# Embedding lookup and MLP on one core: late gathers split two and two between first and last step, and an extra TensorE pass over its loop

## The edit

Tables A7 and A8 are gathered both for step 0 and for the last step, and A5 and A6 are read in every step. The gathered rows get a buffer of their own. For A7 and A8 the split into hi and lo in step 0 subtracts straight from SBUF, without ScalarE's copy to PSUM. VectorE's two fills move ahead of these two tables. TensorE's loop gets an outer loop of two runs: in run 0 only step 0 enters the body, and all guarded parts of it are jumped over; in run 1 everything is executed. The gram products are issued in two halves with a guard each.

```diff
-FIRST_LATE, LAST_LATE = 0, 4
+FIRST_LATE, LAST_LATE = 2, 2
...
-        staged = [sb(f"staged{i}", [P, MAX_BLOCKS, D]) for i in range(STAGES)]
-        late_emb = staged[STAGES - 1][:, 0:PAIR * LAST_GATHERED, :].rearrange("p (m s) d -> p m s d", s=PAIR)
+        staged = [sb(f"staged{i}", [ROWS_PER_BLOCK, MAX_BLOCKS, D]) for i in range(STAGES)]
+        late_emb = sb("late_emb", [P, LAST_GATHERED, PAIR, D])
...
-                        pool.wait_ge(s_oh, made(0, NOH - 1))
+                        pool.wait_ge(s_fill, filled(0, ("A", NOH - 1)))
...
-            def gram(step, slot):
-                pe.wait_ge(s_free, copied(step, ("A", NOH - 1) if slot == 0 else ("T", 1, GROUPS - 1)))
-                pe.wait_ge(s_bot_in, step * PAIR + slot + 1)
-
-                pe.wait_ge(s_gT, step * PAIR + slot + 1)
-                for q in range(QUAD):
+            def gram(step, slot, half):
+                if half == 0:
+                    wait_for_features(step, slot)
+                for q in range(half * QUAD // 2, (half + 1) * QUAD // 2):
                     for s in range(P // QUAD):
                         e = embT[:, slot, s * QUAD + q, 0:N_FEAT]
                         last = pe.matmul(gram_ps[s * QUAD:s * QUAD + N_FEAT, q, 0:N_FEAT], e, e, start=True, stop=True)
-                last.then_inc(s_gram, 1)
+                if half == 1:
+                    last.then_inc(s_gram, 1)
...
-            pe.wait_ge(s_ident, 1)
-            with pe.Fori(0, STEPS) as step:
-                read_table(step, 0)
...
-                gram(step, 1)
-                h2_products(step, 0)
+            with pe.Fori(0, 2) as run, pe.Fori(0, STEPS) as step, pe.If(step <= run * STEPS):
+                with pe.If(run != 0):
+                    pe.wait_ge(s_ident, 1)
+                    read_table(step, 0)
...
+                    for j in range(GROUPS):
+                        transpose_group(step, 0, j)
+                        table_or_late(step, 3 + j)
+                    table_or_late(step, 8)
+                with pe.If(run != 0):
+                    transpose_group(step, 1, 0)
+                    transpose_group(step, 1, 1)
+                    gram(step, 0, 0)
+                with pe.If(run != 0):
+                    gram(step, 0, 1)
+                with pe.If(run != 0):
+                    transpose_group(step, 1, 2)
+                    with pe.If(step != 0):
+                        h2_products(step - 1, 1)
+                    pe.wait_ge(s_w, 16 * 6)
+                    transpose_pairs(step, 0)
+                    transpose_group(step, 1, 3)
+                    h1_begin(step, 0)
+                    h1_next(step, 0, 2)
+                    transpose_group(step, 1, 4)
+                    h1_next(step, 0, 3)
+                with pe.If(run != 0):
+                    gram(step, 1, 0)
+                with pe.If(run != 0):
+                    gram(step, 1, 1)
+                with pe.If(run != 0):
+                    h2_products(step, 0)
...
+                if m in late_tables(0):
+                    return
...
+                if m in late_tables(0):
+                    dve.wait_ge(s_hi, m + 1)
+                    nc.vector.tensor_tensor(out=table_lo[:, OH_AT[m]:OH_AT[m] + OH_BLOCKS[m], :],
+                                            in0=staged[m % STAGES][0:ROWS_PER_BLOCK, 0:OH_BLOCKS[m], :],
+                                            in1=table_hi[:, OH_AT[m]:OH_AT[m] + OH_BLOCKS[m], :].bitcast(fp32),
+                                            op=ALU.subtract).then_inc(s_oh, 1)
+                    return
...
-            dve.wait_ge(s_oh, made(0, NOH - 1))
-            nc.vector.memset(gram_ps[:, :, :], 0.0).then_inc(s_gT, 1)
-            nc.vector.memset(h2_sb[:, :, :], 0.0).then_inc(s_h2, 1)
+                if m == late_tables(0).start - 1:
+
+                    dve.wait_ge(s_oh, made(0, m))
+                    nc.vector.memset(gram_ps[:, :, :], 0.0).then_inc(s_gT, 1)
+                    nc.vector.memset(h2_sb[:, :, :], 0.0).then_inc(s_h2, 1)
```

More of the change, by code:

```diff
@@ L347, in transpose_group, with wait_for_features @@
                 last.then_inc(s_fill, 1)
-            def gram(step, slot):
+            def gram(step, slot, half):
+                if half == 0:
+                    wait_for_features(step, slot)
+                for q in range(half * QUAD // 2, (half + 1) * QUAD // 2):
+                    for s in range(P // QUAD):
+                        e = embT[:, slot, s * QUAD + q, 0:N_FEAT]
+                        last = pe.matmul(gram_ps[s * QUAD:s * QUAD + N_FEAT, q, 0:N_FEAT], e, e, start=True, stop=True)
+                if half == 1:
+                    last.then_inc(s_gram, 1)
+            def wait_for_features(step, slot):
                 pe.wait_ge(s_free, copied(step, ("A", NOH - 1) if slot == 0 else ("T", 1, GROUPS - 1)))
@@ L353, in gram @@
                 pe.wait_ge(s_gT, step * PAIR + slot + 1)
-                for q in range(QUAD):
-                    for s in range(P // QUAD):
-                        e = embT[:, slot, s * QUAD + q, 0:N_FEAT]
-                        last = pe.matmul(gram_ps[s * QUAD:s * QUAD + N_FEAT, q, 0:N_FEAT], e, e, start=True, stop=True)
-                last.then_inc(s_gram, 1)
             def transpose_pairs(step, slot):
@@ new lines, in _ @@
+            with pe.Fori(0, 2) as run, pe.Fori(0, STEPS) as step, pe.If(step <= run * STEPS):
[3 more added lines that the diff above has]
+                    with pe.If(step != 0):
+                        transpose_pairs(step - 1, 1)
+                    read_table(step, 1)
+                    with pe.If(step != 0):
+                        h1_begin(step - 1, 1)
+                        h1_end(step - 1, 1)
+                    read_table(step, 2)
+                    for j in range(GROUPS):
[10 more added lines that the diff above has]
+                    transpose_group(step, 1, 2)
+                    with pe.If(step != 0):
+                        h2_products(step - 1, 1)
[12 more added lines that the diff above has]
+                    h2_products(step, 0)
```

## The computation

```python
# ids: (2048, 26); tbl_0 .. tbl_25: 1,000 to 125,000 rows x 128, float32
e = jnp.stack([tbl_0[ids[:, 0]], tbl_1[ids[:, 1]], ..., tbl_25[ids[:, 25]]], axis=1)
all_emb = jnp.concatenate([bottom[:, None, :], e], axis=1)      # (2048, 27, 128)
gram = jnp.einsum('bfd,bgd->bfg', all_emb, all_emb)
z = gram[:, _TRIU_I, _TRIU_J]                                   # (2048, 351)
h = jnp.concatenate([z, bottom], axis=1)
h = jnp.maximum(h @ W_top1 + b_top1, 0.0)                       # 512
h = jnp.maximum(h @ W_top2 + b_top2, 0.0)                       # 256
y = h @ W_top3                                                  # (2048, 1)
```

## The kernel as it stood

| what | before |
| --- | --- |
| median of 3 runs (lowest to highest) | 377.5 us (377.38 to 378.49) |
| profiled execution: its own time, its span | 380.99 us, 379.2 us |
| TensorE matmul busy | 341.1 us (90%) |
| GpSimd busy | 265.2 us (70%) |
| VectorE busy | 220.4 us (58%) |
| ScalarE busy | 158.9 us (42%) |
| chain that ended last: TensorE, ScalarE, VectorE, DMA, issue | 76%, 8%, 7%, 4%, 4% |

### Its profile

How to read it: one execution, slowest core, us unless ns; L and a number is a source line. 1 busy time by engine, 2 the same in 40 slices (tenths; PEclk the granted TensorE clock), 3 DMA queues, 4 the chain that set the end, 5 groups by cost and what they waited for, 6 DMA issues and landing times.

```text
span 379.2 us, 14136 instructions
## 1 busy us (share of the span) xinstructions
PE 341.1 (90%) x6313; PEld 318.3 (84%) x6313; DVE 220.4 (58%) x151; ACT 158.9 (42%) x305; POOL 265.2 (70%) x286
## 2 busy tenths in 40 slices
PE   0677658999999998999999999999999999999996
PEld 0677648899889997899889997899988998899785
DVE  3799760369437694358644694476852695464121
ACT  2679523134333344234441444334442443424732
POOL 6777777777777777777777777777777777777100
PEclk9989987899999999999999999999999999999999
DMA  6999952233331342224322343313422222222000
GB/s 167 251 233 235 283 166 79 52 89 96 91 76 48 104 104 70 76 59 107 106 61 69 83 106 83 74 54 106 103 63 76 84 68 55 55 55 60 17 0 3
DMA packets 24375, 35.72 MB, mean 94 GB/s; under 512 B 6612, under 2 KB 18276, under 8 KB 24360
## 3 DMA queue, kind: packets, MB, share of 16 engines
q0 software_dynamic: 8960, 18.37, 19.1%
q1 hardware_dynamic: 15400, 17.18, 17.9%
HBM read 35.51 MB, written 0.01 MB: 94 GB/s over the span
## 4 chain that ended last, share of the span: by engine, by line
PE 76%; ACT 8%; DVE 7%; DMA 4%; issue 4%; SPq 0%; DVEq 0%
PE ring L312 34%; PE gram_ps L357 14%; PE mlp_ps L373 12%; PE ring L346 5%; PE mlp_ps L402 5%; DMA staged<-tbl 4%; PE mlp_ps L369 4%; DVE onehot L546 4%; ACT embT L454 3%; PE ring L365 2%; DVE gramT L570 2%; ACT table_hi L476 1%; ACT gram_ps L482 1%; ACT pairs L462 1%; DVE table_lo L559 1%
## 5 line engine op out<-in xcount | busy, mean ns | idle before, releaser
L284 POOL DMA_INDIRECT emb<-tbl,ids_sb x272 | 257.0, 945 | 84.0 <-issue 78.3
L546 DVE TENSOR_TENSOR onehot<-oh_ids_sb,row_ids_ps 125x2560 fp32r<-125x2560 int32 (+1 forms) x68 | 176.2, 2600 | 43.2 <-PE ring L312 36.9
L312 PE MATMUL ring<-onehot,table_hi 125*128 125x256 f32 x624 | 161.6, 297 | 21.5 <-DVE table_lo L559 19.8
L312 PE MATMUL ring<-onehot,table_lo 125*128 125x256 f32 x624 | 154.5, 285 | 0.0
L454 ACT COPY embT<-ring 128x256 f32<-128x256 f32 (+2 forms) x152 | 92.6, 676 | 127.7 <-PE ring L312 99.7
L312 PEld LDWEIGHTS ring<-onehot,table_hi 125*128 125x128 f32 x624 | 121.0, 194 | 25.9 <-issue 19.3
L312 PEld LDWEIGHTS ring<-onehot,table_lo 125*128 125x128 f32 x624 | 121.3, 194 | 0.2
L570 DVE STREAM_TRANSPOSE gramT<-gram_ps 128x864 f32<-128x864 f32 x16 | 17.3, 1083 | 88.4 <-PE gram_ps L357 88.4
L357 PE MATMUL gram_ps<-embT 128*27 128x27 f32 x4096 | 51.8, 194 | 9.1 <-issue 3.8
L357 PEld LDWEIGHTS gram_ps<-embT 128*27 128x27 f32 x4096 | 43.7, 104 | 18.4 <-issue 15.1
L373 PE MATMUL mlp_ps<-pairsT,w1z_sb 117*128 117x128 f32 x384 | 51.7, 278 | 0.1
(11 more groups left out here) (29 smaller groups left out, 86.2 us busy)
## 6 DMA issues: line engine op xcount, KB each, us to landing
oh_ids_sb<-oh_ids SPq DMA_DIRECT2D x68, 128.0 KB
emb<-tbl,ids_sb POOLq DMA_INDIRECT x272, 2.5
staged<-tbl SPq DMA_DIRECT2D x5, 560.0 KB
staged<-tbl SPq DMA_DIRECT2D x4, 448.0 KB
botT<-bottom SPq DMA_DIRECT2D x16, 64.0 KB, 2.1
w1z_sb<-w_pairs SPq DMA_DIRECT2D x1, 702.0 KB
w_sb<-w SPq DMA_DIRECT2D x1, 512.0 KB
staged<-tbl SPq DMA_DIRECT2D x5, 65.0 KB
```

Source lines behind the costliest of these rows:

```text
L284: pool.indirect_dma_start(out=emb[:, slot, row, :], out_offset=None, in_=tables[row], in_offset=bass.IndirectOffsetOnAxis(ap=ids_sb[:, ste ...
L312: last = pe.matmul(out, part[:, OH_AT[m] + b, :], onehot[m % 2][:, b, :], start=(b == 0 and part is table_hi), stop=(b == n - 1 and part i ...
L546: made_it = nc.vector.tensor_tensor(out=onehot[m % 2][:, 0:n, :], in0=oh_ids_sb[0:ROWS_PER_BLOCK, m, :].unsqueeze(1).to_broadcast([ROWS_PE ...
```

## Measured

The kernel now needs 5.5% more time.

The kernel became slower: 398.59 us (median of 4 runs, 396.69 to 400.25) against 377.44 us for the kernel before (median of 4); the ratio is 1.0552 with a 95% interval of 1.0499 to 1.0605, so about 21 us were lost. Ratios count fast runs only: of 13 later runs of the kernel before, one took 537.83 us at a granted TensorE clock of 0.57, against about 0.98 in the others.

The account below looks back on a forecast made before the run. TensorE was taken to bound the kernel from step 1 on; 377.5 - 6 (step 0) + 2.7 (last step) + 1 (guards) = 375.2 us, stated as 374.7 us for a possibly earlier clock rise; range 371.5 to 378.5 us.

Parts of the forecast that it names:

- The step that failed: Step 0: the empty pass loads code while TensorE would wait for the first table anyway; part of about 6 us gained.
- The slower way that the prediction named: Empty pass: about eight jumps wait some 2 us each, ending after 16 us; kernel about 379.5 us; slower had 0.16.
- the reading of them as first loading of code: Gram stretches of step 0: TensorE's unexplained stalls of 2.06 and 1.78 us are first loading of code.
- The gain of the split in step 0: Step 0: with A7 and A8 gathered, gram products need only A6, some 4 us earlier; little more can be kept.
- The weights: Step 0: they come behind A8's staging and TensorE needs them right after slot 0's gram products, limiting the gain.
- The last step: Two reads of 1.91 us with T groups, about 4.7 us, replace half of 3.89 us of ScalarE copies: 2.7 us more.
- The guards in the steady steps: A guard in the middle of each of 16 gram products adds 0.05 to 0.1 us, about 1 us.
- Gathers: GpSimd's gathers number as many as before, stand 0.3 us or less each time, and end near 353 us, early enough.

## Afterwards

### Why the prediction was wrong

The prediction was 374.7 us (371.5 to 378.5), faster. The main cause of the 21 us is the empty pass: TensorE's first table read began at 38.77 us instead of 12.79 us, because the pass waited 29.7 us at five guards for code to be loaded; with the pass alone added to the kernel before, the time rose by 5.2%, and with the split of the gathers alone by 0.4%, which is not clear of noise.

- **The step that failed:** that the empty pass does its loading "while TensorE would wait for the first table anyway". The idle time ahead of the first read was 12.8 us; the pass took nearly 38. Five of its seven jumps each waited for a 16 KB block of code: 3.0 to 3.3 us each when the table loads were held back, up to 8.4 us among them. In straight running the same loading goes on beside the work: the kernel before loaded six such packets between 35 and 69 us, and TensorE stood still for only two of them, 2.06 and 1.78 us, with the packets on their way before it stood (they started at 50.9 and 64.2 us; the stalls began at 51.4 and 65.3 us). At the five jumps the packet started only 0.8 to 5.4 us after the jump did, and TensorE had no other work meanwhile. The pass bought off 3.84 us of stalls with jumps that took 29.7 us.
- **The slower way that the prediction named** had this mechanism (each jump waits for code, the first read is late) but at 2 us for a jump and a delay of 3 to 4 us, so it ended at 379.5 us. It was mis-sized: five jumps measured 29.7 us, the seven empty steps and the loops' ends some 6.4 us more (with the empty steps moved behind step 0's real run the first read came at 32.34 us instead of 38.77 us), and the delay was 26 us.
- **What the delay became:** 13.4 us of it were left at the start of step 1. From first read to the end of step 0 the changed kernel took 46.3 us against 58.9 us. Of these 12.6 us, 3.84 us are the two stalls that no longer occur: there the reading of them as first loading of code was right, for they remained (1.74 and 1.84 us) with the split alone and are gone with the pass, and each ended 1.3 to 1.5 us after a code packet had landed, as the slow jumps did. A part is TensorE's clock, as the windows below show. The rest, that tables were loaded meanwhile, is only argued. Not more was won back, as the tables' preparation had stood still too, and the chain of waits runs through it from 43 to 63 us: VectorE had split two of the nine tables by 16.84 us and then made no further one-hot matrix until TensorE's first read was done, 26.3 us later (waits of after: engine, line, waited for: us in total, times, longest us):

```profile
DVE onehot L563 <- PE ring L311: 63.7, 22, 26.3
```

Windows of the kernel before, then of the changed kernel (us; busy time and count of PE, PEld, DVE, ACT, POOL; then granted clock, DMA share, GB/s):

```profile
47.00:60.00 13.00, 8.66 (x282) 7.39 (x281) 6.61 (x3) 4.37 (x9) 9.95 (x11) 0.77 0.52 151
60.00:72.00 12.00, 10.08 (x295) 8.95 (x294) 1.40 (x2) 2.59 (x7) 8.95 (x11) 0.82 0.23 63
```
```profile
47.00:60.00 13.00, 10.86 (x74) 10.25 (x75) 13.00 (x11) 10.07 (x15) 7.79 (x9) 0.87 0.55 153
60.00:72.00 12.00, 9.75 (x298) 8.27 (x298) 8.89 (x7) 8.38 (x14) 9.56 (x9) 1.00 1.04 290
```

From 60 us the changed kernel's clock is full, the 2.4 GHz level; the eight second-layer products at the end of step 0 took 1.98 us instead of 3.27 us.

- **The gain of the split in step 0**, put at some 4 us by having two tables gathered instead of read there, was mis-sized. With the split alone, the gram products started 0.8 us earlier and step 1 0.55 us earlier. The four gathers that now come first, about 1.25 us apart, delay slot 1's gathers, whose transposes stand ahead of the gram products in TensorE's order; the last of them landed at 45.64 us, hardly before the 46.74 us at which A8's read had ended in the kernel before. The weights, which the forecast took for the limit there, end no wait of TensorE in either kernel's trace.
- **The last step** was forecast 2.7 us longer, for two more tables read there; step 7 and the tail took 2.8 us longer, and 2.6 us longer with the split alone. This term held.
- **The guards in the steady steps** were put at 1 us; steps 1 to 6 were 0.5 us shorter, and a guard that does not jump takes 0.07 us there.
- **Gathers:** they ended at 357.8 us (forecast near 353 us) and held nothing up in the last step; TensorE's late start left them more room.

The page "Runtime: NRT & Kernel Launch" of the Trainium skill, section "Instruction fetch mechanics", says that a taken branch to a page outside those held "forces a DMA fetch of the target page before execution can continue". The five slow guards, 3.1 to 8.4 us each with one code packet in the time of each, agree. That section also calls the memory for code "only 2 cache lines"; here the trace differs for TensorE, as six blocks of 16 KB were loaded in the empty pass and none in steps 1 to 6, which go over the same code, and the far jumps of the empty steps took 0.22 us. "Advanced Engine Details and Errata", section "ISA Cache", gives TensorE 128 KB in lines of 16 KB; the code packets of about 16 KB, six of which were kept, agree with that.

### What to carry to other kernels

A pass that jumps through code in order to load it pays, as here, the full latency for every block, one after the other, at the moment when the first data loads fill the DMA engines; straight running hid most of the same loading (four of six blocks cost no stall). Set the pass's length, as measured at the guards, against the idle time that it is to fill: here 38 us against 13, for stalls of 3.84 us. And when an engine stands for long on "issue", look at the compares and branches of its sequencer, line by line, which no busy time counts.

### What was not expected of the hardware

- A guard's jump into code not yet loaded took 3.0 to 3.3 us with nearly idle DMA engines and up to 8.4 us with full ones. A jump within loaded code took 0.22 us, and a guard passed without a jump 0.07 us.
- Seven empty runs of a loop body of over a thousand instructions cost about 6 us (0.22 us for nearly every one of the loop's compares). One more code packet started in that stretch, at 32.3 us, without a stall, and no 16 KB packet followed in the steps.
